# Placing the last stage's ready steps ahead of the last attention unit's products, in a transformer block on eight cores

### What is the reference?

```python
x = L0_attn_x                                            # 4 x 2048 x 512, float32
x = x + 0.5 * ffn(layernorm(x))
x = x + attention(layernorm(x))
x = x + 0.5 * ffn(layernorm(x))

def attention(x):                                        # 16 heads of 32, causal
    q, k, v = rope(split(x @ Wqkv.T + bqkv))
    att = softmax(causal(q @ k.T / sqrt(32)))
    return (att @ v) @ Wproj.T + bproj

def ffn(x):                                              # M = 64 units, INNER = 16
    s = x @ Win + bin_
    h = relu(s[..., None] * W1 + b1)
    g = einsum('btmh,mh->btm', h, W2) + b2
    return g @ Wout + bout
```

### Which lines change?

In the list of wishes the steps of the last stage, the highest group first, come ahead of the attention's main steps (scores, values, sums), and `early` comes behind them; before, all of them came behind the main steps. The plan's durations for the steps of the last stage are replaced by others. Spare products are issued only for steps of the last stage that stand behind the last unit in the order.

```diff
-FINAL_TENSOR_TIME = {"early": 1.95, "proj": 0.65, "turn": 0.22, "inputs": 1.3, "hidden": 0.11, "inner": 0.92, "out": 0.87}
+FINAL_TENSOR_TIME = {"early": 1.95, "proj": 0.65, "turn": 0.44, "inputs": 1.52, "hidden": 0.23, "inner": 1.1, "out": 0.54}
...
-            done = self.hold("dve", self.hold("act", ready, 0.27), 0.35)
+            done = self.hold("dve", self.hold("act", ready, 0.41), 0.35)
...
-            pe = self.matmul(kind, ready, FINAL_TENSOR_TIME[kind])
+            whole = kind == "proj" and x[1] < EARLY_FROM
+            pe = self.matmul(kind, ready, FINAL_TENSOR_TIME[kind] + (FINAL_TENSOR_TIME["early"] if whole else 0.0))
             if kind in ("turn", "inputs"):
-                done = self.hold("dve", self.hold("act", pe, 0.27), 0.33)
+                done = self.hold("dve", self.hold("act", pe, 0.45), 0.42)
             else:
-                done = self.hold("act" if kind in ("hidden", "inner") else "dve", pe, 0.35 if kind == "hidden" else 0.6)
+                done = self.hold("act" if kind in ("hidden", "inner") else "dve", pe,
+                                 {"hidden": 0.46, "inner": 0.47}.get(kind, 0.65))
...
-        wish = ["rows"] + (["top", "main", "early"] + finals if behind else ["main", "early"] + finals + ["top"])
+        wish = ["rows"] + finals[::-1] + (["top", "main", "early"] if behind else ["main", "early", "top"])
...
+    uses_in_units = sum(x[0] in FINAL_TENSOR_TIME for x in steps[:steps.index(("take", *UNITS[-1]))])
...
-    first_spare = next(x for x in uses if x[0] in SPARE_COLUMNS)
+    first_spare = next(x for n, x in enumerate(uses) if n >= uses_in_units and x[0] in SPARE_COLUMNS)
...
-        if kind in SPARE_COLUMNS and (kind not in ("out",) or x[1] == 0):
+        if use_at[step] >= use_at[first_spare] and kind in SPARE_COLUMNS and (kind != "out" or x[1] == 0):
             spare_product(pe, SPARE_COLUMNS[kind])
```

### What does the profiler show before the change?

One profiled execution on the slowest core, in us unless ns is written; L12 is line 12 of the kernel. 1 busy time (PEld: TensorE's weight loads), 2 busy tenths in 40 slices (PEclk: granted clock), 3 DMA queues, 4 the chain that ended last, 5 costly groups with the idle time before them and its releaser, 6 DMA issues.

```text
span 633.5 us, 9151 instructions; the slowest of 8 cores (619.8 to 633.5 us)
## 1 busy us (share of the span) xinstructions
PE 565.4 (89%) x3340; PEld 353.6 (56%) x3340; DVE 422.0 (67%) x1022; ACT 282.0 (45%) x608; POOL 252.6 (40%) x143
## 2 busy tenths in 40 slices
PE   0687979898889898978999999998999999997896
PEld 0434756676768676544445544555555653475763
DVE  4775797657548588867668676684767748447542
ACT  2426224421301012537646576463665668721643
POOL 1180431044072358606654396543647286110000
PEclk9968998999999999989999989998799998999999
DMA  7912035313584836899302960029600070000011
GB/s 177 300 49 91 2 104 179 132 37 99 181 182 147 187 100 146 181 212 146 114 1 44 205 152 0 1 43 202 156 1 0 2 229 22 1 2 2 0 67 66
DMA packets 49692, 62.75 MB, mean 99 GB/s; under 512 B 4304, under 2 KB 31952, under 8 KB 49584
## 3 DMA queue, kind: packets, MB, share of 16 engines
q1 hardware_dynamic: 49568, 61.79, 38.3%
q10 hardware_dynamic: 80, 0.39, 0.4%
HBM read 39.63 MB, written 22.64 MB: 98 GB/s over the span
## 4 chain that ended last, share of the span: by engine, by line
PE 57%; DMA 13%; DVE 12%; ACT 8%; SPq 5%; issue 3%; POOL 2%; DVEq 0%; ACTq 0%; POOLq 0%
PE ps L1102 10%; PE ps L1128 9%; PE ps L1145 9%; PE ps L459 9%; DMA s_q<-q_t 8%; PE ps L1165 5%; SPq L970 4%; DMA f_x_sb<-in_x 3%; PE ps L1760 3%; POOL f_products L373 2%; ACT s_probs L1203 2%; PE ps L447 2%; PE ps L1110 2%; ACT s_hid L1840 2%; DVE f_xn L603 2%
## 5 line engine op out<-in xcount | busy, mean ns | idle before, releaser
L1203 ACT ACTIVATE s_probs<-ps 128x512 f32<-128x512 f32 (+3 forms) x384 | 162.6, 502 | 75.5 <-PE ps L1128 72.0
L1230 DVE TENSOR_REDUCE s_chunk_max<-ps 128x1 f32<-128x512 f32 x192 | 126.0, 683 | 44.1 <-PE ps L1102 43.9
L1068 POOL TENSOR_TENSOR s_sums<-s_probs 128x2048 f32<-128x2048 f32 (+1 forms) x26 | 111.3, 4281 | 79.2 <-ACT s_probs L1203 45.7
L1102 PE MATMUL ps<-s_k,s_q 96*128 96x512 f32 (+1 forms) x320 | 120.0, 432 | 15.4 <-DMA s_q<-q_t 8.8
L1128 PE MATMUL ps<-s_q,s_k 106*128 106x512 f32 (+3 forms) x384 | 119.1, 380 | 3.7 <-ACT s_probs L1203 2.6
L459 PE MATMUL ps<-f_w_mm,f_xt 128*128 128x512 f32 x480 | 118.8, 398 | 3.0 <-DVE f_projected L642 2.3
L373 POOL TENSOR_TENSOR f_products<-f_projected,f_rope 128x512 f32<-128x512 f32 x48 | 60.6, 1289 | 131.3 <-DVE f_projected L645 127.0
L459 PEld LDWEIGHTS ps<-f_w_mm,f_xt 128*128 128x128 f32 x480 | 89.1, 189 | 24.1 <-DVE f_projected L642 2.7
L1227 DVE CUSTOM_DVE_ANT_0 ps<-ps,s_masks_bf 128x256 f32<-128x256 f32 (+1 forms) x128 | 70.9, 563 | 33.9 <-PE ps L1102 33.7
L1102 PEld LDWEIGHTS ps<-s_k,s_q 96*128 96x128 f32 x320 | 60.5, 198 | 58.7 <-ACT s_probs L1203 15.7
L1128 PEld LDWEIGHTS ps<-s_q,s_k 106*128 106x128 f32 x384 | 69.7, 193 | 37.1 <-ACT s_probs L1203 21.4
(11 more groups left out here) (101 smaller groups left out, 673.2 us busy)
## 6 DMA issues: line engine op xcount, KB each, us to landing
s_k<-k_t SPq DMA_DIRECT2D x21, 512.0 KB, 13.0
k_t<-f_qk_parts SPq DMA_DIRECT2D x32, 256.0 KB, 3.4
s_q<-q_t SPq DMA_DIRECT2D x21, 256.0 KB, 14.2
q_t<-f_qk_parts SPq DMA_DIRECT2D x16, 256.0 KB, 2.9
v_all<-f_projected SPq DMA_DIRECT2D x4, 1024.0 KB, 6.2
s_v<-v_all SPq DMA_DIRECT2D x8, 512.0 KB, 15.7
f_x_sb<-in_x SPq DMA_DIRECT2D x3, 1024.0 KB, 7.3
f_projected<-in_w_qkv SPq DMA_DIRECT2D x4, 768.0 KB, 13.8
```

The source lines that it names most:

```text
L1068: eng.tensor_tensor(out, source, probs[:, tile_at[x] % PROB_SLOTS, :, c0:], ALU.add)\
L1102: mm = pe.matmul(bank[:, 0:width], q_sb[a][0:3 * DH, h, row:row + P], k_sb[a][0:3 * DH, h, GTOK * c:GTOK * c + width], start=True, stop=True)
L1203: act.activation(probs[:, tile % PROB_SLOTS, h, c0:GTOK], ps[:, bank_of["st", hg, g, t, h], c0:GTOK], ACT.Exp)\
L1230: dve.tensor_reduce(largest, scores, AX_X, ALU.max).then_inc(max_free, 1)
```

### How long did it take before?

| | |
|---|---|
| time, median of 3 runs | 632.24 us (630.99 to 644.11) |
| profiled execution: its own time / its span | 635.37 us / 633.5 us (core 0) |
| spans of the eight cores | 619.8 to 633.5 us, clock 0.957 to 0.981 |
| TensorE busy, whole span | 565.4 us (89%) |
| TensorE, ScalarE, VectorE busy, 560 to 570 us | 10.00, 2.15, 7.02 us |
| the same, 580 to 590 us | 6.98, 2.69, 7.94 us |
| TensorE in one group of 256 tokens: `inputs` / `inner` / `out` | 1.4 / 1.0 / 2.0 us |
| the same: `turn`, four, at 0.22 to 0.24 / `hidden`, eight, at 0.12 | 0.9 / 1.0 us |
| ScalarE in one group: four copies of `turn` at 0.38, `inputs`, eight `hidden` at 0.51, `inner` | 1.5, 0.5, 4.1, 0.5 us |
| last unit, one pair of full tiles on TensorE: scores / values / sums | 2.2 / 1.9 / 0.9 us |

### What did the forecast say?

TensorE was taken to bound the last unit and what follows: 23 + 10.9 + 29 + 2.5 = 65.4 us against 74.2, less 5 us for costs, leaves about 4 us gain: 628.0 us, range 620 to 634.

### Did it help?

New time over old: 1.0272, so slower.

The changed kernel takes 659.61 us (median of 4 runs, 647.97 to 665.20) against 638.17 us (630.99 to 645.24) for the kernel before. Some runs of both are disturbed on one half of the chip; by the undisturbed ones the ratio is 1.0272, with a 95% interval of 1.02 to 1.0345: slower by about 17 us. The profiled execution took 647.97 us.

What follows compares the result with a forecast made beforehand.

Steps and rivals of the forecast that it cites:

- That TensorE bounds the kernel there: Last unit: TensorE is busy without a gap and stays the limit; behind it four groups take 74.2 us.
- 23 us of work: Last unit, from 536.3 us: groups 0 and 1 fit in its remaining some 23 us; the unit ends that much later.
- That ScalarE had time to spare: Last unit: exponentials take 15.0 of 22.8 us, so ScalarE has room.
- Table loads: Square roots of two groups fall between exponentials: four loads of 1.28 us, 5 us, badly hidden by three score banks.
- 5 us for everything against the change: Deduction of 5 us for table loads and some 36 inserted steps that break the order, leaving about 4 us gain.
- What would fit in the unit: Groups 0 and 1 go into the last unit; `early`, two short projections and two groups' way remain behind it.
- 10.9, 29 and 2.5 us: Behind the last unit: 48 projection matmuls 10.9 us, the way of two groups 29 us, the last store 2.5 us.
- The unit's closing division: End of the last unit: with `early` moved into the gaps, this division might be left uncovered.
- the strongest way to the other side: Table loads and three banks stall remaining pairs' scores, closing division uncovered: about 12 us on top instead of 5, 635 us.
- Spare products as a gain: Early groups: seven long spare products at 0.24 us and eight at half that gone from each, 5 us together.
- the 9 us that the prediction had before its deductions: Last unit's remainder and what follows: 65.4 us against 74.2, before 5 us is taken off.

### Why was the prediction wrong?

**The outcome.** 628 us was forecast, 4 us faster; the kernel became slower, by a ratio of 1.0272. The main cause is that the last stage's steps among the exponentials of the last attention unit made TensorE wait for ScalarE, which runs its own part in order, above all for table loads, and that TensorE then worked at a lower clock. From the end of the last unit but one to the end of the span the kernel before takes 109.6 us and the changed one 126.1 us. With copies in place of the square roots, and so without the five loads of 1.28 us, the changed kernel took 115.9 us: 10.2 of the 16.5 us. TensorE's idle time in that stretch fell from 22.7 to 17.9 us with it, and its busy time from 103.4 to 98.0 us (11.8 and 97.9 us in the kernel before).

**That TensorE bounds the kernel there: right for the kernel before, wrong for the changed one.** Its busy time without a gap in the last unit was read as a limit that any inserted work would only push out. 23 us of work were to make the unit end 23 us later. It ended 36.3 us later, 3.0 us of them ahead of its first sums and 33.3 us behind them, and the part behind the unit shrank by only 19.8 us. That ScalarE had time to spare was right: from 533 us to the end it stood idle for 20.8 us waiting for scores. But once steps with answers from ScalarE and VectorE stood among the scores, the waits decided.

**Table loads: seen, sized at half.** The prediction took four loads, 5 us, as part of 5 us for everything against the change. A load took 1.28 us, as forecast. But there were five. Each of the two square roots between exponentials cost two loads, one to the square root's table and one back. At the first pair (562.7 and 564.9 us) TensorE waited 1.15 us for the rows normalised with the square root's result, at the second (579.5 and 581.0 us) 3.3 us for the exponentials behind it. Then TensorE came back at a lower clock: 16 products took 3.40 us behind the first pair of loads, and 1.85 us in the kernel without them. Over the unit behind its first sums the granted clock was 0.93 to 0.94 on the eight cores with the loads and 0.99 to 1.00 without. The same copy in the kernel before changed nothing (ratio 0.9995, 0.9974 to 1.0016), and there the one load ran beside 17.5 us of projection. The Trainium skill, on the page "ScalarE: Activation LUTs", section "What ACT_TABLE_LOAD costs", gives about 1283 ns for the load, with which the traces agree (1.28 us), and a drain of about 1380 ns beside it. No separate drain shows here: the load at 564.93 us ended where the next exponential began, at 566.22 us. The Trainium skill, on the same page, section "Table sets: the hidden batching unit", says that cheap functions such as relu and copy are in every set; here too, only the square roots and the exponentials behind them had loads.

**What would fit in the unit: wrong.** The prediction moved the whole of groups 0 and 1 into it, 23 us, and left `early` behind the unit. In the trace the unit held 84 of the 96 projection matmuls, `early` among them, and of the feed-forward network only `turn` and `inputs`, mostly of group 0; all 32 `hidden`, all `inner` and all `out` steps of four groups stood at its end or behind it. The wishes let `early` in wherever the scores, with three banks left, weren't ready: 21 projection matmuls, 4.76 us, stood between every three scores, so the exponentials came late. And with the highest group first, group 1's projection stood ahead of group 0's. So the part behind the unit took 54.2 us, not the 42.4 us that 10.9, 29 and 2.5 us add up to. But `early` isn't what kept the network's steps out: with it held back until the unit had ended, the unit held the same 12 matmuls of `turn`, 12 of `inputs` and 2 of `hidden`. The order of the two groups was not tried alone, and what kept the steps out stays open.

**The unit's closing division: named as the strongest way to the other side, with the right direction and too little time.** 635 us was given for it; the ratio stands for about 17 us more than before. The wait had a form that the prediction did not see: the first spare product writes the bank of the denominators, so it waited 4.5 us for the reciprocals while steps of groups 0 and 1 were ready behind it. With spare products beginning later, 3.3 us of the stage were gone. Behind that wait the granted clock was 0.56 (596 to 600 us), and 0.77 over 590 to 620 us, where the kernel before had 1.00. With `early` held back the wait was 1.5 us, and the clock over 590 to 620 us was 1.00. The Trainium skill, "TensorE: Matmul & The Clock Gate", section "What's actually happening", says that the throttled state is the default and activity releases it, by which the stretch behind a wait is the slow one; the trace agrees.

**A step on ScalarE's side that was missed: 3.0 us.** The second half of the last head group's split moved one place, in front of four exponentials, and ScalarE waited 2.22 us for VectorE's division with them behind it. With it put back the way to the unit's first sums was 11.3 us, as before (11.7), and not 14.7.

**Spare products as a gain: no sign of one.** 5 us were to be saved by leaving them out. Put back in the unit, behind each step's wait, they made the stage 2.9 us longer on the mean (125.8 to 130.4 us on the eight cores, against 125.4 to 126.4), 2.1 us of it in the unit behind its first sums, where an estimated 1.8 us of work had been added, and the clock there stayed low (0.91 to 0.93). So in the unit they did cost about their own time. But most steps that carry them had stayed behind the unit, so little was saved.

**What adds up.** Without the table loads, with spare products later and with the split put back, the changed kernel's stage took 110.7 us, against 109.6 before, and 632.56 and 632.92 us in all against 631.40 and 633.85 (the two fastest runs of each). These three account for 15.4 of the 16.5 us. What is left is the order itself with the plan's new durations, and together they bring nothing of the 9 us that the prediction had before its deductions. The new durations alone cost 3.4 us of the stage (ratio 1.0026, 0.9979 to 1.0074), the new wishes and spare-product rule alone 11.3 us (6.9 to 13.9 by core), and the durations on top of them the other 5.2 us. With the old durations the three costs weren't taken away, so a small gain of the order may be hidden there. Holding `early` back gave 8.0 us alone and 0.9 us once the table loads were gone, so it isn't a separate cause: without the loads its matmuls had filled waits in the unit, and with it held back TensorE was idle there for 5.0 us instead of 2.9, at a clock of 0.95 to 0.96 instead of 0.99 to 1.00.

### What carries over to other kernels?

An engine that is busy without a gap in the kernel before is no promise that inserted work costs only its own time: ask what each inserted step makes the other in-order engines do ahead of what the busy one waits for. Between exponentials a square root costs a table load there and one back; two of them and a third behind the unit cost 10.2 us here, with the waits and the slower matmuls that followed. So place such steps where ScalarE's next results aren't wanted. And look for the first instruction behind a move that has a wait of its own: a spare product that had always been late enough can become the one that blocks.

### What did the runs show of the hardware?

A single wait was followed by a slower clock: one of 4.5 us, to 595.3 us, by 0.56 over 596 to 600 us, and one of 3.3 us for exponentials, to 582.6 us, by 0.71 over 583 to 588 us. Shorter waits went both ways. Between 565.2 and 568.2 us TensorE waited 1.15 and 0.22 us, and the granted clock of 568 to 573 us was 0.66. But in the kernel before it was busy for only 7.39 of the 11 us from 577 us, with no wait above 1.3 us, and the clock stayed at 1.00. What parts the two isn't shown. So a table load on ScalarE was paid for twice: of the 10.2 us that five loads cost, 4.8 us are less idle time of TensorE and 5.4 us less busy time, and the loads themselves are 6.4 us at most.
